# First self-attention stacks in halves, held-back bulk loads, cross-attention work moved into self-attention, and spikes counted by compares

**Profiler page.** One profiled execution on the slowest core, in us unless ns is written; L12 is line 12 of the kernel. 1 busy time (PEld: TensorE's weight loads), 2 busy tenths in 40 slices (PEclk: granted clock), 3 DMA queues, 4 the chain that ended last, 5 costly groups with the idle time before them and its releaser, 6 DMA issues.

```text
span 978.8 us, 10547 instructions
## 1 busy us (share of the span) xinstructions
PE 596.1 (61%) x3604; PEld 307.4 (31%) x3604; DVE 592.1 (60%) x1233; ACT 441.1 (45%) x796; POOL 224.4 (23%) x317
## 2 busy tenths in 40 slices
PE   3496888787474887865523323333745674549993
PEld 1012222222112565533412212212422432427652
DVE  1495869798007675318887897784623535953543
ACT  2024777777373565442315436423325361024653
POOL 4100240101004343033322333212000000550111
PEclk8557989899686798877855555555579897659997
DMA  5922404000503100000004000100222000000000
GB/s 112 242 35 33 67 1 67 1 3 17 64 7 51 14 2 1 1 1 0 1 7 13 1 0 1 21 11 11 24 34 29 9 1 0 1 1 1 1 22 22
DMA packets 25141, 22.74 MB, mean 23 GB/s; under 512 B 8944, under 2 KB 24312, under 8 KB 24832
## 3 DMA queue, kind: packets, MB, share of 16 engines
q1 hardware_dynamic: 24224, 21.28, 13.3%
q10 hardware_dynamic: 864, 0.79, 0.6%
HBM read 7.08 MB, written 1.05 MB: 8 GB/s over the span
## 4 chain that ended last, share of the span: by engine, by line
PE 37%; DVE 30%; ACT 11%; issue 8%; DMA 5%; POOL 4%; SPq 4%; ACTq 1%; DVEq 0%; POOLq 0%
PE ps L539 28%; PE ps L546 5%; DVE max_t L1184 4%; SPq L436 3%; ACT x_t L869 3%; DMA arena<-parts 3%; PE ps L654 3%; DMA q_st<-max_p 2%; ACT arena L939 2%; DVE ln_st L1146 2%; DVE arena L1442 1%; DVE arena L1288 1%; DVE arena L1459 1%; DVE q_st L1461 1%; DVE arena L1228 1%
## 5 line engine op out<-in xcount | busy, mean ns | idle before, releaser
L1184 DVE TENSOR_REDUCE max_t<-ps 128x1 f32<-128x512 f32 x256 | 159.4, 681 | 60.1 <-PE ps L539 58.5
L539 PE MATMUL ps<-arena,q_st 48*128 48x512 bf16 (+2 forms) x768 | 131.5, 301 | 81.0 <-DMA arena<-parts 34.1
L939 ACT ACTIVATE arena<-ps 128x1024 f32<-128x1024 f32 x128 | 125.8, 1023 | 59.2 <-PE ps L539 58.5
L539 PE MATMUL ps<-arena,v_aug 128*32 128x512 f32 (+1 forms) x768 | 111.0, 652 | 11.2 <-ACT o_f L1003 10.3
L539 PE MATMUL ps<-q_st,arena 51*128 51x512 bf16 (+1 forms) x320 | 102.2, 421 | 20.2 <-DMA q_st<-max_p 17.5
L539 PEld LDWEIGHTS ps<-arena,q_st 48*128 48x128 bf16 (+1 forms) x768 | 48.4, 109 | 184.4 <-DVE max_t L1184 90.9
L539 PE MATMUL ps<-mats,arena 128*128 128x128 f32 x544 | 77.4, 296 | 14.2 <-POOL arena L1654 12.4
L1563 POOL TENSOR_TENSOR ln_rs<-ln_mv,consts 128x4 f32<-128x4 f32 x32 | 7.6, 239 | 312.2 <-DVE ln_mv L1149 312.2
L539 PEld LDWEIGHTS ps<-mats,arena 128*128 128x128 f32 x544 | 70.0, 205 | 24.6 <-DVE arena L1247 12.6
L546 PE MATMUL ps<-mats,x_t 128*128 128x128 f32 x80 | 20.4, 404 | 86.5 <-ACT x_t L869 86.5
L869 ACT ACTIVATE x_t<-ln_in,ln_rs 128x128 f32<-128x128 f32 x96 | 39.5, 485 | 36.4 <-POOL ln_rs L1566 36.4
(11 more groups left out here) (216 smaller groups left out, 1120.3 us busy)
## 6 DMA issues: line engine op xcount, KB each, us to landing
q_st<-parts SPq DMA_DIRECT2D x48, 128.0 KB
q_st<-parts SPq DMA_DIRECT2D x48, 64.0 KB
mats<-in_mats SPq DMA_DIRECT2D x1, 2688.0 KB, 17.8
arena<-parts SPq DMA_DIRECT2D x36, 64.0 KB
x_t<-in_x_t SPq DMA_DIRECT2D x1, 1024.0 KB
out_x<-x_t SPq DMA_DIRECT2D x16, 64.0 KB, 1.7
rows<-in_rows SPq DMA_DIRECT2D x1, 960.0 KB
arena<-parts SPq DMA_DIRECT2D x48, 19.2 KB
```

The source lines that it names most:

```text
L539: return nc.tensor.matmul(out, lhs, rhs, start=start, stop=stop, **k)
L939: nc.scalar.activation(e_buf[:, r % 4, j:j + 2, :], ps[:, j:j + 2, :], ACT.Exp, scale=SCALE)\
L1184: nc.vector.tensor_reduce(max_t[:, u % 2, t, at:at + 1], ps[:, banks[0], :], AX_X, ALU.max, negate=True).then_inc(S["a_max"], 1)
```

**Starting point.**

- measured time, median of 3: 978.36 us
- the profiled execution, its own time: 980.62 us
- span of the profile: 978.8 us
- granted TensorE clock, mean: 0.749
- busy: TensorE matmul / VectorE / ScalarE / GpSimd: 596.1 / 592.1 / 441.1 / 224.4 us
- chain that ended last: PE 37%, VectorE 30%, ScalarE 11%, issue 8%, DMA 5%
- reductions to row maxima, L1184: 159.4 us busy, 256 instructions
- load of the remaining weights: 2688 KB, 17.8 us from issue to landing

**Task.**

```python
def _L0_attn_ref(x, w_Q, w_K, w_V):
    q, k, v = ...                                  # heads of 8 channels
    scores = jnp.einsum('bhtd,bhsd->bhts', q, k) / jnp.sqrt(HD)
    probs = jax.nn.softmax(scores, axis=-1)
    return jnp.einsum('bhts,bhsd->bhtd', probs, v)
...
def _L0_xattn_ref(q, k, v, mask, wq, wk, wv, wo):  # 77 context rows
    scores = jnp.einsum('bhqd,bhkd->bhqk', xq, xk) / math.sqrt(HD) + mask
    attn = jax.nn.softmax(scores, axis=-1)
    return jnp.einsum('bhqk,bhkd->bhqd', attn, xv) @ wo
...
def _L0_ffn_ref(x, W_fc, W_proj):
    h = jnp.square(jax.nn.relu(jnp.einsum('bsd,fd->bsf', x, W_fc)))
    y = jnp.einsum('bsf,df->bsd', h, W_proj)
    def step(mem, _):
        reset = spike_fn(mem - 1.0)
        mem_new = 0.9 * mem + y - reset
        return (mem_new, spike_fn(mem_new - 1.0))  # spike_fn(u) = u > 0
    _, spks = jax.lax.scan(step, mem0, None, length=5)
    return jnp.sum(spks, axis=0) / 5
...
```

**Patch.** It does four things. The first batch's stacks are sent in two halves of four head pairs each, in the order in which their parts are ready, with the first batch's weights laid out for that; the constants are loaded once both halves have landed. The stack of the cross-attention keys moves to a buffer of its own and is sent in three pieces, after the maxima 4, 5 and 6; the query stacks of cross-attention batches 0 and 1 are sent from steps 68 and 84. The four score tiles of cross-attention batch 0 run at steps 116 to 125 of self-attention, and the cross-attention loop is four steps shorter. The number of spikes is counted by comparing y in PSUM with five constants, without ScalarE's copy. (dynamic_dma_scratch_size is set to 2048 as well.)

```diff
+def spikes(y):
+
+    y, mem, count = np.float32(y), np.float32(0), 0
+    for _ in range(5):
+        reset = np.float32(mem - np.float32(1) > 0)
+        mem = (np.float32(0.9) * mem + y) - reset
+        count += int(mem - np.float32(1) > 0)
+    return count
+
+
+def spike_levels():
+
+    out = []
+    for n in range(5):
+        lo, hi = 0, int(np.array([4.0], np.float32).view(np.uint32)[0])
+        while hi - lo > 1:
+            mid = (lo + hi) // 2
+            if spikes(np.array([mid], np.uint32).view(np.float32)[0]) > n:
+                hi = mid
+            else:
+                lo = mid
+        out.append(float(np.array([lo], np.uint32).view(np.float32)[0]))
+    return out
+
+
+LEVELS = spike_levels()
...
-EARLY = (100, 104, 108, 116)
+EARLY = (58, 68, 84, 114)
+K_STACK = {4: 0, 5: 1, 6: 2}
+AHEAD_OF_CROSS = (116, 119, 122, 125)
...
-MATS = ["q0", "k0", "v0", "xq", "xk", "xv", "xo", "fc0", "fc1", "fc2", "fc3", "pj0", "pj1", "pj2", "pj3",
+MATS = ["q00", "k00", "v0", "q0", "k0", "xq", "xk", "xv", "xo", "fc0", "fc1", "fc2", "fc3", "pj0", "pj1", "pj2", "pj3",
...
-        zs = arena[:, 0:2 * TB * NH * CTX].rearrange("p (u t h k) -> p u t h k", u=2, t=TB, h=NH)
-        at_ = 2 * TB * NH * CTX
-        kc_st = arena[:, at_:at_ + NH * CTX].bitcast(BF16).rearrange("p (u h k) -> p u h k", u=2, h=NH)
-        at_ += NH * CTX
-        pt_b = arena[0:CTX, at_:at_ + 2 * 4 * SEQ].rearrange("p (u h q) -> p u h q", u=2, h=4)
-        at_ += 2 * 4 * SEQ
-        x_mx = arena[:, at_:at_ + 2 * NH].rearrange("p (u h) -> p u h", u=2)
-        at_ += 32
-        a_f = arena[:, at_:at_ + SEQ]
-        at_ += SEQ
-        w_sizes = arena[:, at_:at_ + 4 * P]
-        at_ += 4 * P
-        assert 8192 <= at_ <= 16384
+        ZW = TB * NH * CTX
+        zs = [arena[:, at:at + ZW].rearrange("p (t h k) -> p t h k", t=TB, h=NH) for at in (8192, 0)]
+        pt_b = [arena[0:CTX, at + ZW:at + ZW + 4 * SEQ].rearrange("p (h q) -> p h q", h=4) for at in (0, 8192)]
+        a_f = arena[:, 15360:15360 + SEQ]
+        w_sizes = arena[:, 15872:15872 + 4 * P]
...
-                                                                  "cross": 2}):
+                                                                  "cross": 2, "s": 3}):
...
+                if k in AHEAD_OF_CROSS:
+                    yield ("s", AHEAD_OF_CROSS.index(k))
+                if k - 2 in AHEAD_OF_CROSS:
+                    yield ("p", AHEAD_OF_CROSS.index(k - 2))
...
-            for k in range(NT + 11):
+            for k in range(NT + 7):
 
                 if k == 1:
                     yield ("ln_b", -1, 0)
                 if k == 2:
                     yield ("q", NB - 1, 0)
-                for kind, lag in (("pt", 5), ("s", 0), ("p", 1), ("pv", 6), ("norm", 7)):
-                    if 0 <= k - lag < NT:
+                for kind, lag in (("pt", 1), ("s", -4), ("p", -3), ("pv", 2), ("norm", 3)):
+                    first = TB if kind in "sp" else 0
+                    if first <= k - lag < NT:
                         yield (kind, (k - lag) // TB, (k - lag) % TB)
-                for kind, lag in (("at", 8), ("wo", 9), ("ln_b", 12)):
+                for kind, lag in (("at", 4), ("wo", 5), ("ln_b", 8)):
...
+        def first_stack(engine, t, h, j, src, part_of):
+
+            for s in range(SLOTS):
+                if part_of[s] == j:
+                    for e in range(2):
+                        to, at = 64 * e + s * HD, 64 * e + 32 * h
+                        engine.dma_start(t[to:to + HD, 0, UNIT * h:UNIT * h + UNIT, :], src[at:at + 32, j, :])\
+                              .then_inc(S["stack_rest" if h else "stack_dma0"], 16)
...
-            sp.wait_ge(S["q_lo"], 1)
-            stacks(q4, 0, parts[:, 0], Q_PART)
+            for h in range(2):
+                for j, part in enumerate(("hi", "mid", "lo")):
+                    sp.wait_ge(S["q_" + part], 1)
+                    first_stack(sp, q4, h, j, parts[:, 0], Q_PART)
+            sp.wait_ge(S["stack_dma0"], 16 * 4 * SLOTS)
+            sp.wait_ge(S["stack_rest"], 16 * 4 * SLOTS)
             sp.dma_start(x_t[:, :, :], d["x_t"]).then_inc(S["load_s"], 16)
...
+            def cross_keys(third):
+
+                for s in range(2 * third, 2 * third + 2):
+                    for e in range(2):
+                        at, columns = 64 * e + s * HD, 2 * CTX * e
+                        sp.dma_start(kc_st[at:at + HD, :, :, :],
+                                     parts[:, 0, K_PART[s], columns:columns + 2 * CTX]).then_inc(S["x_dma0"], 16)
...
-                elif kind == "cross" and i < 3:
+                elif kind == "cross" and 0 < i < 3:
                     sp.wait_ge(S["x_lo"], i + 1)
-                    sp.wait_ge(S["st"], (NB - 1) * NH * 2)
-                    if i == 0:
-                        for c in range(NB):
-                            cross_stack(0, kc_st, c, CTX, K_PART, c * CTX)
-                    else:
-                        cross_stack(i, q_st, i - 1, SEQ, Q_PART, 0)
+                    sp.wait_ge(S["st"], 2 * NH * 2)
+                    cross_stack(i, q_st, i - 1, SEQ, Q_PART, 0)
...
+                    if i in K_STACK:
+                        sp.wait_ge(S["x_lo"], 1)
+                        cross_keys(K_STACK[i])
...
+            def cross_scores(b, t, banks):
+                n = TB * b + t
+                if t == 0:
+                    pe.wait_ge(S["x_dma0"], 16 * SLOTS * 2)
+                    pe.wait_ge(S[f"x_dma{1 + b}"], 16 * SLOTS)
+                for i, bank in enumerate(banks):
+                    out = take(bank, ("x_z", 3 * n + i + 1))
+                    for h in range(6 * i, min(6 * i + 6, NH)):
+                        at = (h - 6 * i) * CTX
+                        last = mm(out[:, at:at + CTX], stack(q_st, b, STACK, h, t * P, t * P + P),
+                                  kc_st[64 * (b % 2):64 * (b % 2) + STACK, h, b // 2, :])
+                    last.then_inc(S["x_s"], 1)
...
+                    if i == HALF * TB:
+                        pe.wait_ge(S["stack_rest"], 16 * 4 * SLOTS)
...
+            def cross_exp(b, t):
+                z = zs[b % 2][:, t, :, :]
+                act.wait_ge(S["x_sub"], TB * b + t + 1)
+                nc.scalar.activation(z, z, ACT.Exp).then_inc(S["x_p"], 1)
...
-                        for s in range(SLOTS):
-                            for e in range(2):
-                                at = 64 * e + s * HD
-                                act.dma_start(k4[at:at + HD, 0, :, :], parts[64 * e:64 * e + 64, 1, K_PART[s], :])\
-                                   .then_inc(S["stack_dma0"], 16)
+                        for h in range(2):
+                            for j in range(3):
+                                first_stack(act, k4, h, j, parts[:, 1], K_PART)
...
-                if b > 0:
-                    act.wait_ge(S["f_yraw"], b)
-                    if b > 2:
-                        act.wait_ge(S["ln_mv"], 2 * NB + b - 2)
-                    nc.scalar.copy(fy[:, (b - 1) % 2, :], ps[:, 3 + (b - 1) % 2, :]).then_inc(S["f_y"], 1)
...
+            def mask_and_max(b, t, banks):
+                n, z = TB * b + t, zs[b % 2][:, t, :, :]
+                if t == 0 and b >= 2:
+                    dve.wait_ge(S["x_pt"], 4 * (4 * (b - 1)))
+                if n == 0:
+                    dve.wait_ge(S["load_s"], 16 * N_SMALL)
+                for i, bank in enumerate(banks):
+                    lo, hi = 6 * i, min(6 * i + 6, NH)
+                    dve.wait_ge(S["x_s"], 3 * n + i + 1)
+                    nc.vector.scalar_tensor_tensor(
+                        z[:, lo:hi, :], ps[:, bank, 0:(hi - lo) * CTX].rearrange("p (h k) -> p h k", k=CTX),
+                        SCALE, mask[:, t:t + 1, :].to_broadcast([P, hi - lo, CTX]), ALU.mult, ALU.add)\
+                        .then_inc(S["x_z"], 1)
+                dve.wait_ge(S["x_z"], 3 * (n + 1))
+                if n >= 2:
+                    dve.wait_ge(S["x_sub"], n - 1)
+                nc.vector.tensor_reduce(x_mx[:, n % 2, :], z, AX_X, ALU.max).then_inc(S["x_mx"], 1)
...
-            TH, SP_ = 1.0, [0.9, 0.2]
             for b in range(NB + 1):
                 if b > 0:
                     c = b - 1
                     stt = nc.vector.scalar_tensor_tensor
-                    y = fy[:, c % 2, :]
-                    dve.wait_ge(S["f_y"], c + 1)
-
-                    nc.vector.tensor_scalar(fs[:, 0, :], y, TH, None, ALU.is_gt)
-                    after(stt(fs[:, 1, :], y, SP_[0], y, ALU.mult, ALU.add))
-                    after(stt(fs[:, 2, :], y, TH, fs[:, 1, :], ALU.is_gt, ALU.subtract))
-                    acc, m, t_ = 0, 2, 1
-                    for k in range(3):
-                        new_acc, u_ = 3 + k % 2, 1
-                        stt(fs[:, new_acc, :], fs[:, m, :], -TH, fs[:, acc, :], ALU.is_lt, ALU.add)
-                        after(stt(fs[:, 1, :], fs[:, m, :], SP_[0], y, ALU.mult, ALU.subtract))
```

(66 more changed lines are left out.)

13 lines of the change are left out of this document (4 added, 9 removed).

**Outcome.** Faster: a run takes 4.3% less time than it did.

The changed kernel takes 937.5 us, the median of 4 runs (932.57 to 943.45), beside 979.89 us before: the ratio is 0.9571, 95% interval 0.95 to 0.9642. The profiled execution took 932.57 us with a span of 930.8 us, so the traces differ by 48.0 us and the medians by 42.4.

The account below looks back on a forecast made before the run. The prediction took the kernel as a line of stages joined by waits, each gain counting at its stage's last wait. Gains of 10 + 15 + 16 + 20 = 61 us, less a little for TensorE's clock, gave 918 us, range 900 to 940.

Parts of the forecast that it names:

- the spike count: Feed-forward stage: five compares replace thirteen VectorE passes and a ScalarE copy goes; counted as 20 us, not 28.
- the loop through LayerNorm and TensorE: Feed-forward stage: LayerNorm, transposes and matmuls bind once VectorE needs some 5.5 us per batch, so 20 us, not 28.
- the early sending of the keys: End of self-attention: cross-attention key copies leave earlier in pieces, removing most of TensorE's 15.69 us wait; 15 us.
- Scoring the first tiles of cross-attention at the end of self-attention: End of self-attention: four tiles scored in the tail nearly remove the 24 us fill but lengthen the tail; 16 us.
- the fill: Between first cross tile scored and first transposes of its weights: 24 us that nearly goes.
- the tail of self-attention: End of self-attention: exponentials and matmuls of the four inserted tiles lengthen it by some 8 us.
- The start: First batch's stacks in halves, bulk loads held back: scores begin near 23 us instead of 38; 10 us kept.
- the held-back loads: Start: loads run until some 60 us, queued ahead of first maxima and second batch's stacks, taking back part of the gain.

**Why the prediction was right in time and wrong in two of its terms.**

The forecast was 918 us within 900 to 940, as a sum of four gains, 61 us. The kernel went from 979.89 to 937.5 us, 42.4 us less (ratio 0.9571, 0.95 to 0.9642). The sum was 18.6 us too high, and the width of the range made up for it: the median lies 2.5 us inside the slow end, and two of the four executions (940.9 and 943.45) lie beyond it.

**The main cause is the spike count, 20 us of the 42, and it was sized right.** The prediction said that VectorE bounds the feed-forward stage, and that five compares in place of thirteen passes give 20 us, the loop through LayerNorm and TensorE taking over. With the old count put back into the changed kernel it took 957.25 us, 19.8 us more, and the stage went back from 31.2 to 50.7 us with VectorE busy for 44.79 of them. In the changed kernel VectorE is busy for 22.36 us and waits 6.86 us for TensorE ahead of the third batch, and TensorE waits 8.3 us in the stage for ScalarE's last pass of the LayerNorm: the loop that was to take over did. Fewer passes alone would have given 28 us by the prediction's working; the 8 us taken off for that loop were a judgement, not worked out from rows, and came out well. Reading y from PSUM costs something in one instruction of five: the first compare takes 0.69 us against 0.43 from SBUF before, the four that follow 0.69 on average, as most passes took before. The Trainium skill (VectorE: DVE Perf Modes, "Why PSUM operands drop a tier") says that a PSUM operand holds a float32 instruction to the slowest mode; the first compare agrees.

**The second cause is the early sending of the keys, and it was sized right too.** The prediction took 15 us for TensorE's wait of 15.69 us for the last maxima, which stood on SyncE's queue behind the copies of the cross-attention keys. Without that wait, and with the score tiles left in the cross-attention loop, the kernel took 939.05 us; with the keys, the query stacks and their projections late again as well, 952.54 us, and TensorE again waited 13.93 us for the last maxima. By the ratios to the kernel before (0.9603 and 0.9744) that is 13.8 us.

**Scoring the first tiles of cross-attention at the end of self-attention was mis-sized: 16 us forecast, 1.6 measured (3.1 by the ratios).** The step that failed is that the fill, the 24 us from the last output transposes of self-attention to the first transposes of cross-attention weights, would nearly go, while the tail of self-attention before it grew by some 8. The kernel without the move took 939.05 us, with it 937.5, a difference within the intervals. The fill only went from 24.7 to 9.2 us, since the first weight transposes stand behind the transposes of the last self-attention LayerNorm in TensorE's order, which waited 5.8 us for ScalarE. And the tail grew by 12.8, from 30.5 to 43.3 us: ScalarE got 5.1 us more of work, waited 2.6 us more for TensorE, and stood still for another 5.1 us, as the exponential of each tile comes two steps behind its scores in ScalarE's order, before GpSimd has subtracted the maximum (2.25 us each). The prediction counted the exponentials and matmuls there and left out that a waiting exponential blocks those of self-attention behind it. With the exponentials five steps behind, and the tiles three steps earlier, that wait was gone, the tail took 36.5 us and the kernel 927.17 (the intervals just overlap). TensorE's granted clock in the tail was 0.70 with the move, 0.89 without it and 0.83 with the exponentials further behind; how much of the tail's length is the clock's the runs don't separate. Moving the LayerNorm behind the first transposes brought them forward by 9.1 us but the kernel took 940.43: the cross-attention loop then ran at a granted clock of 0.76 instead of 0.85, so what that order is worth stays open.

**The start gave 7.4 us instead of 10, and the reason given was wrong.** The prediction had the first scores begin 15 us sooner with the first batch's stacks in halves, and took off 5 because the held-back loads, on the same queue, would delay the first maxima and the second batch's stacks. The first half was to land some 3 us after its issue, a figure from no row; with part of the issues moved it is seen to take 3.6. The scores did begin at 24.4 us instead of 38.4, and the last and largest of the loads had landed at 48.9 us, before the first maxima were sent at 53.4. What took the gain was ScalarE, for which the prediction had no term: sending in halves doubled its DMA issues, and it issued 24 in 18.1 us (12 in 8.8 before) ahead of its copy of the second batch's values, which frees the third PSUM bank of the scores, so TensorE made two scores at 24.4 us and then waited 7.2 us. With the second half of those issues behind the copies the wait was gone, the first maxima went out 6.8 us earlier, the second batch's stacks landed 13.8 us earlier than before the change instead of 7.4, and the kernel took 931.13 us (the intervals overlap). The Trainium skill (DMA: Bandwidth & Descriptors, "Issuing engines are not separate DMA queues") calls the issuing time usually small relative to the DMA; at 0.75 us an issue, on an engine that has copies to make, it was not small here. The start was not undone in a run of its own. By the ratios, the old spike count put back (0.9787 against 0.9571), the keys sent late (0.9744 against 0.9603) and the tiles moved back (0.9603 against 0.9571) add up to 21.1 + 13.8 + 3.1 = 38.0 of 42.0 us. That leaves 4 us for the start and all else; intervals of about 0.4 to 0.7% each way make it a rough figure. The trace shows where the rest of the 7.4 us went: the steps from the second batch's stacks to the tail took 162.4 us instead of 159.5, which leaves 4.5. The sum had no term for these steps, into which the cross-attention copies and projections were moved. That the move is what lengthened them is likely but not shown: in the other traces of the same start they took 159.2 to 166.7 us.

**What to carry to other kernels.**

Price a piece of work that is moved into another engine's idle time in that engine's order: besides its busy time, ask what it waits for and what stands behind it, since an instruction that waits 1.9 us for a third engine holds up all that follows. A DMA issue on a computing engine is work of that engine, here 0.75 us each, and belongs behind the copies that free buffers. Where one engine is busy for nine tenths of a stage, fewer passes on it pay until the next loop binds: here the passes alone promised 28 us and 19.8 were measured. For work that is moved into an earlier stage, look at that stage's length too: here it was 2.9 us longer, and the sum had no term for it.

**What the runs showed of the hardware.**

The same cross-attention loop, in the same order on TensorE and with equal work, took 129.5 us from the last self-attention transposes to the first spike compare in the changed kernel and 138.7 us in the run that moved only ScalarE's issues. In both, TensorE's granted clock was 0.50, the lower level (1.2 GHz), through the first 9 us, where it worked for 3.2 us and waited for the LayerNorm. In the 25 us after that it was 0.83 in the one and 0.64 in the other. The changed kernel:

```profile
284.50:293.50 9.00, 3.19 (x25) 2.68 (x26) 4.70 (x14) 1.65 (x4) 4.52 (x6) 0.50 0.40 44
293.50:318.50 25.00, 22.63 (x195) 16.15 (x193) 17.91 (x27) 16.14 (x25) 8.70 (x5) 0.83 0.25 32
```

The run with ScalarE's issues moved:

```profile
278.50:287.50 9.00, 3.17 (x24) 2.66 (x25) 4.69 (x14) 1.65 (x4) 4.48 (x6) 0.50 0.45 52
287.50:312.50 25.00, 22.33 (x155) 15.94 (x155) 14.35 (x21) 14.32 (x21) 7.41 (x4) 0.64 0.25 32
```

TensorE is as busy in both, and does 195 matmuls in the one and 155 in the other; over the whole loop it is busy for 101.01 and 108.96 us with the same 763 matmuls. So how much of the upper level is granted after a lull is not the same from run to run, and the loop with less of it took 9 us more, as much as a whole term of the sum. The same holds for the steps of self-attention ahead of the tail: with 886 or 887 matmuls they took 159.2 us at a granted clock of 0.97 with the exponentials further behind, and 166.7 us at 0.92 with the old spike count, though neither edit touches them. Nine us is also the distance between the two pairs of times of the changed kernel (933 and 942 us); that the clock is what parts them is likely but not shown, since only one of the four was profiled.
